# Down projection of a routed Kronecker feed-forward: two-part gather in column halves, spread between the tiles

### What does this kernel compute?

```python
def kmoe(x_flat, W_router, A, B, scale, bias, d_in1, d_in2, d_out1, d_out2, top_k):
    logits = x_flat @ W_router.T
    vals, idx = jax.lax.top_k(logits, top_k)
    probs = jax.nn.softmax(vals, axis=-1)
    xs = x_flat.reshape(-1, d_in1, d_in2)
    Ag = A[idx]
    Bg = B[idx]
    Y = jnp.einsum('nkoi,nij,nkpj->nkop', Ag, xs, Bg)
    out = jnp.einsum('nkop,nk->nop', Y, probs).reshape(-1, d_out1 * d_out2)
    return out * scale + bias
...
h = kmoe(x_flat, W_up, A_up, B_up, scale_up, bias_up, 32, 32, 64, 64, 2)
h = jax.nn.gelu(h, approximate=False)
y = kmoe(h, W_down, A_down, B_down, scale_down, bias_down, 64, 64, 32, 32, 2)
```

### What does the change do?

Each table is split in two operands of 128 rows (high and middle parts stacked in one, the low part over zeros in the other) in place of three block operands. A gather unit is 8 columns of a table, each by two parts and two halves of the PE's columns (x); it fills two PSUM banks, 0 and 1 for A, 2 and 3 for B. A is multiplied by the router's probability as DVE evicts it; ACT evicts B. The tables have two buffers, and the units of a quarter are gathered between the tiles of the quarter before. d1 has 64 rows, by row halves and column halves, and u, d1 and d2 take two tiles at once; ACT and DVE each copy half of u, now without the probability. There is one buffer of u. The one-hot tables, the products that make them and the router's buffers are laid out anew to match. The early steps of the next attention layer stand at pairs 13 and 15.

```diff
 buffers
-        u_bd = lambda t: region_t[:, (t % 2) * 1024:(t % 2) * 1024 + 1024]
+        u_bd = region_t[:, 0:2048]
-        dn_part = [region_x.bitcast(BF16), region_a[:, 12288:16384].bitcast(BF16),
-                   region_r.bitcast(BF16)]
+        dn_hm, dn_lo = region_r[:, 0:2048].bitcast(BF16), region_r[:, 2048:4096].bitcast(BF16)
-        a_bd = region_a[:, 0:8192]
-        b_nat = region_a[:, 8192:12288]
+        a_nat = lambda q: region_a[:, ((q + 1) % 2) * 8192:((q + 1) % 2) * 8192 + 4096]
+        b_nat = lambda q: region_a[:, ((q + 1) % 2) * 8192 + 4096:((q + 1) % 2) * 8192 + 8192]
...
-        ATT1_EARLY = {3: 0, 6: 1}
+        PAIRS = TILES // 2
+        ATT1_EARLY = {13: 0, 15: 1}
+
+        A_UNITS = lambda T: () if T // 4 > 2 or T % 4 == 0 else ((0,), (1,), (2, 3))[T % 4 - 1]
+        B_UNITS = lambda T: (() if T // 4 > 3 else (3,)) if T % 4 == 0 else () if T // 4 > 2 else ((0,), (1,), (2,))[T % 4 - 1]
...
 ScalarE, the split
+            act.wait_ge(xbd_pool, 2 * TILES)
+            act.wait_ge(h_ready, TILES)
+            raw = lambda tb: raw_dn[:, tb * 2048:(tb + 1) * 2048]
+            hm = lambda tb: dn_hm[:, tb * 2048:(tb + 1) * 2048]
+            lo = lambda tb: dn_lo[:, tb * 2048:(tb + 1) * 2048]
+            for tb in range(2):
+                copy(hm(tb), raw(tb)).then_inc(split_act, 1)
+            for tb in range(2):
+                act.wait_ge(split_dve, tb + 1)
+                copy(lo(tb)[0:64, :], raw(tb)[0:64, :]).then_inc(split_act, 1)
+                copy(hm(tb)[64:128, :], raw(tb)[64:128, :]).then_inc(split_act, 1)
+            for tb in range(2):
+                act.wait_ge(split_dve, tb + 3)
+                copy(lo(tb)[0:64, :], raw(tb)[0:64, :]).then_inc(split_act, 1)
...
 VectorE, the split
-            for part in range(2):
-                for x in range(2):
-                    dve.wait_ge(split_act, SPLIT + 2 * part + x + 1)
-                    raw = raw_dn[64 * x:64 * x + 64, :].rearrange("p (m i) -> p m i", m=64)
-                    v = dn_part[part].rearrange("p (m x i) -> p m x i", m=64, x=2)
-                    dve.tensor_tensor(raw, raw, v[64 * x:64 * x + 64, :, x, :], ALU.subtract
-                                      ).then_inc(split_dve, 1)
+            for tb in range(2):
+                dve.wait_ge(split_act, SPLIT + tb + 1)
+                raw = raw_dn[:, tb * 2048:(tb + 1) * 2048]
+                dve.tensor_tensor(raw, raw, dn_hm[:, tb * 2048:(tb + 1) * 2048], ALU.subtract).then_inc(split_dve, 1)
+            for tb in range(2):
+                dve.wait_ge(split_act, SPLIT + 2 * tb + 3)
+                raw = raw_dn[0:64, tb * 2048:(tb + 1) * 2048]
+                dve.tensor_tensor(raw, raw, dn_lo[0:64, tb * 2048:(tb + 1) * 2048], ALU.subtract).then_inc(split_dve, 1)
...
 one-hot tables, a helper that ScalarE calls for x = 0 and VectorE for x = 1
+        def down_one_hot(copy, x):
+            src = banks[:, x, :]
+            yield copy(oh_a_T[:, x * 512:(x + 1) * 512].rearrange("p (s P k) -> p k s P", s=2, k=2),
+                       src.rearrange("p (k s P) -> p k s P", k=2, s=2))
+            for c in range(2):
+                yield copy(oh_b_T[:, c * 512:(c + 1) * 512].rearrange("p (s x u k) -> p x k s u", s=2, x=2, k=2)[:, x],
+                           src.rearrange("p (k s u c) -> p c k s u", k=2, s=2, c=2)[:, c])
...
 ScalarE, the loop of the stage
+            def b_out(q, v):
+                n = 4 * q + v + 1
+                act.wait_ge(db_pe, n)
+                copy(b_nat(q).rearrange("p (S o k) -> p o S k", S=64, k=2)[:, 8 * v:8 * v + 8],
+                     banks[:, 2:4, :].rearrange("p b (r S k) -> p (b r) S k", r=4, k=2)).then_inc(b_ready, 1)
+            for v in range(3):
+                b_out(0, v)
+            for T in range(PAIRS):
+                act.wait_ge(d1_pe, T + 1)
+                if T == 0:
+                    act.wait_ge(split_zero, 2)
+                else:
+                    act.wait_ge(d2_pe, T)
+                copy(u_bd.rearrange("p (m c o) -> p m c o", c=2, o=32)[0:64, :, 0, :],
+                     banks[0:64, 4:6, :].rearrange("p x (m o) -> p (x m) o", o=32)).then_inc(u_act, 1)
+                for v in B_UNITS(T):
+                    b_out(T // 4 + (T % 4 > 0), v)
+                if T in ATT1_EARLY:
+                    attention_step(1, ATT1_EARLY[T])
...
 VectorE, the loop of the stage
+            def a_out(q, v):
+                n = 4 * q + v + 1
+                dve.wait_ge(da_pe, n)
+                pq = prob[:, q * 128:(q + 1) * 128].rearrange("p (S k) -> p S k", k=2)
+                dve.tensor_tensor(a_nat(q).rearrange("p (S o k) -> p o S k", S=64, k=2)[:, 8 * v:8 * v + 8],
+                                  banks[:, 0:2, :].rearrange("p b (r S k) -> p (b r) S k", r=4, k=2),
+                                  spread(pq, 1, 8), ALU.mult).then_inc(a_ready, 1)
+            for v in range(4):
+                a_out(0, v)
+            for T in range(PAIRS + 1):
+                if T < PAIRS:
+                    dve.wait_ge(d1_pe, T + 1)
+                    if T == 0:
+                        dve.wait_ge(split_zero, 2)
+                    else:
+                        dve.wait_ge(d2_pe, T)
+                    dve.tensor_copy(u_bd.rearrange("p (m c o) -> p m c o", c=2, o=32)[64:128, :, 1, :],
+                                    banks[64:128, 4:6, :].rearrange("p x (m o) -> p (x m) o", o=32)).then_inc(u_dve, 1)
+                if T >= 1:
+                    dve.wait_ge(d2_pe, T)
+                    for t in (2 * T - 2, 2 * T - 1):
                         if t >= 4:
-                        dve.transpose(y_r(t), banks[:, 6 + t % 2, 0:128].rearrange(
+                        at = (t % 2) * 128
+                        dve.transpose(y_r(t), banks[:, 6 + (T - 1) % 2, at:at + 128].rearrange(
                             "p (n r b) -> p b n r", n=4, b=4)).then_inc(y_rows, 1)
+                for v in A_UNITS(T):
+                    a_out(T // 4 + 1, v)
+                if T in (8, 9, 11, 12):
+                    k = T - 8 - T // 11
+                    dve.wait_ge(x2, CHUNK * (k + 1))
+                    half_statistics(k, k % 2)
+                if T in (10, 13):
+                    k = 2 * (T // 13)
+                    statistics((k, k + 1), att[1]["stats"], T // 13 + 1, half_done=True)
+                if T in ATT1_EARLY:
+                    attention_step(1, ATT1_EARLY[T])
...
 TensorE, in place of the gather and the tile loop
+            pe.wait_ge(split_act, SPLIT + 8)
+            pe.wait_ge(split_zero, 1)
+            def gather(tb, q, v):
+                if 4 * q + v >= 1:
+                    pe.wait_ge((a_ready, b_ready)[tb], 4 * q + v)
+                oh = (oh_a_T if tb == 0 else oh_b_T).rearrange("p (x f) -> p x f", x=2)
+                for i in range(8):
+                    at = tb * 2048 + (8 * v + i) * 64
+                    for part in range(2):
+                        for x in range(2):
+                            rhs = (oh[:, x, :].rearrange("p (s m) -> p s m", s=2)[:, :, 64 * q:64 * q + 64] if tb == 0 else
+                                   oh[:, x, :].rearrange("p (s x m) -> p s x m", s=2, x=2)[:, :, :, 32 * q:32 * q + 32])
+                            ins = pe.matmul(banks[64 * x:64 * x + 64, 2 * tb + i // 4, (i % 4) * 128:(i % 4 + 1) * 128],
+                                            (dn_hm, dn_lo)[part][:, at:at + 64], rhs,
+                                            start=(part == 0), stop=(part == 1))
+                ins.then_inc((da_pe, db_pe)[tb], 1)
+            def of_token(table, rows, m, k):
+                return table.rearrange("p (s m o k) -> p s m o k", s=2, m=32, k=2)[rows, :, m, :, k]
+            for v in range(4):
+                gather(0, 0, v)
+                if v < 3:
+                    gather(1, 0, v)
+            for T in range(PAIRS + 1):
+                if T < PAIRS:
+                    q = T // 4
+                    if T % 4 == 0:
+                        pe.wait_ge(a_ready, 4 * q + 4)
+                    if T >= 1:
+                        pe.wait_ge(u_act, T)
+                        pe.wait_ge(u_dve, T)
+                    for t2 in range(2):
+                        t = 2 * T + t2
                         ht = by_token(h_all[:, t * 512:(t + 1) * 512])
                         for P in range(2):
+                            for k in range(2):
+                                o = (t2 * 4 + P * 2 + k) * 64
+                                for x in range(2):
+                                    for c in range(2):
+                                        rows = slice(64 * x, 64 * x + 64)
+                                        ins = pe.matmul(banks[64 * c:64 * c + 64, 4 + x, o:o + 64].rearrange("p (s o) -> p s o", s=2),
+                                                        ht[rows, P * 2 + c, k, :],
+                                                        of_token(a_nat(q), rows, (t % 8) * 4 + P * 2 + c, k),
```

(145 more changed lines are left out.)

64 lines of the change are left out of this document (10 added, 54 removed).

### Where does the old version spend its time?

How to read it: one execution, slowest core, us unless ns; L and a number is a source line. 1 busy time by engine, 2 the same in 40 slices (tenths; PEclk the granted TensorE clock), 3 DMA queues, 4 the chain that set the end, 5 groups by cost and what they waited for, 6 DMA issues and landing times. The chain is left out here.

```text
span 544.4 us, 17280 instructions
## 1 busy us (share of the span) xinstructions
PE 436.6 (80%) x7134; PEld 350.0 (64%) x7134; DVE 390.6 (72%) x1010; ACT 312.6 (57%) x616; POOL 227.9 (42%) x457
## 2 busy tenths in 40 slices
PE   1687587737998778794998988889897759999995
PEld 1466464436998778553877777776676536777754
DVE  3678487663767677496897989897786667777732
ACT  2496667344567777667807070644977645566430
POOL 4458855390004344893020103133467226553333
PEclk9998799957999999997999999999999999999998
DMA  6921000000002233002000000002110000000010
GB/s 201 231 71 31 21 0 2 0 1 1 5 5 71 68 105 83 4 1 78 3 2 2 2 3 4 1 2 56 34 47 1 2 0 21 19 20 21 21 39 20
DMA packets 21646, 17.72 MB, mean 33 GB/s; under 512 B 1888, under 2 KB 18656, under 8 KB 21312
## 3 DMA queue, kind: packets, MB, share of 16 engines
q1 hardware_dynamic: 21568, 16.62, 11.4%
HBM read 14.51 MB, written 2.10 MB: 31 GB/s over the span
## 5 line engine op out<-in xcount | busy, mean ns | idle before, releaser
L557 ACT ACTIVATE region_a<-banks 64x512 f32<-64x512 f32 (+2 forms) x74 | 64.2, 949 | 79.2 <-PE banks L1387 57.6
L531 POOL TENSOR_TENSOR region_a<-region_h 128x512 f32<-128x512 f32 x32 | 40.0, 1268 | 43.8 <-DVE region_h L1100 43.6
L499 POOL COPY region_r<-region_x 32x256 f32<-32x256 f32 x64 | 25.2, 394 | 70.7 <-PE banks L1298 67.8
L1387 PE MATMUL banks<-shared,region_x 128*128 128x128 bf16 x256 | 44.7, 219 | 6.4 <-DVE region_a L996 4.8
L1017 DVE TENSOR_TENSOR region_t<-banks,prob 64x512 f32<-64x512 f32 x64 | 44.0, 688 | 4.2 <-PE banks L1409 2.9
L540 POOL TENSOR_TENSOR x_res<-x_res,w_att 128x128 f32<-128x128 f32 x32 | 14.5, 455 | 74.8 <-DVE w_att L1027 74.3
L1387 PE MATMUL banks<-shared,region_r 128*128 128x128 bf16 x256 | 44.7, 219 | 0.0
L1387 PE MATMUL banks<-shared,region_a 128*128 128x128 bf16 x256 | 44.7, 219 | 0.0
L557 ACT ACTIVATE region_h<-banks 128x512 f32<-128x512 f32 (+2 forms) x40 | 29.5, 771 | 17.1 <-PE banks L1509 9.2
L1298 PE MATMUL banks<-region_h,region_r 64*64 64x64 f32 x1024 | 37.8, 217 | 1.8 <-issue 1.8
L1100 DVE SCALAR_TENSOR_TENSOR region_h<-banks,region_h 128x512 f32<-128x512 f32 x32 | 22.1, 691 | 21.7 <-PE banks L1480 13.3
(11 more groups left out here) (212 smaller groups left out, 1264.8 us busy)
## 6 DMA issues: line engine op xcount, KB each, us to landing
x_res<-in_x SPq DMA_DIRECT2D x8, 256.0 KB, 8.6
region_h<-in_ctx SPq DMA_DIRECT2D x8, 256.0 KB, 4.1
region_a<-in_w_down_router SPq DMA_DIRECT2D x16, 128.0 KB, 2.9
region_t<-in_ctx SPq DMA_DIRECT2D x8, 256.0 KB, 2.9
out_x<-x_res SPq DMA_DIRECT2D x8, 256.0 KB, 2.3
region_h<-in_b_up SPq DMA_DIRECT2D x2, 512.0 KB, 7.9
region_h<-in_a_up SPq DMA_DIRECT2D x2, 512.0 KB, 10.8
region_t<-in_a_down SPq DMA_DIRECT2D x8, 128.0 KB, 2.8
```

The costliest lines, as they stand in the source:

```text
L499: pool.tensor_copy(dst, src).then_inc(xbd_pool, 1)
L531: pool.tensor_tensor(h_s(k)[:, part], h1_s[:, part], h2_s[:, part], ALU.add).then_inc(ff["h"], 1)
L557: return act.activation(dst, src, ACT.Copy)
L1387: ins = pe.matmul(banks[:, v % 4, oi * 128:(oi + 1) * 128], part[i][:, tb, 4 * v + oi, :], ohT, start=(i == 0), stop=(i == 2))
```

### How fast was the old version?

| | us |
|---|---|
| median of 3 runs (lowest to highest) | 547.62 (544.31 to 548.95) |
| the profiled execution: its own time, its span | 546.43, 544.4 |
| PE busy (matmul), PEld busy (weight loads) | 436.6 (80%), 350.0 (64%) |
| DVE busy | 390.6 (72%) |
| ACT busy | 312.6 (57%) |
| POOL busy | 227.9 (42%) |

### Did it help?

The edit saved 4.8% of the run time.

| | before | after |
|---|---|---|
| median, us (lowest to highest), 4 runs each | 548.29 (544.31 to 556.67) | 520.97 (520.12 to 526.42) |
| profiled execution: its own time, its span, us | 546.43, 544.4 | 520.83, 519.0 |
| gather's first product to the end of the last second product, us | 259.2 to 377.7 | 252.8 to 348.9 |
| PE, DVE, ACT busy over the span, us | 436.6, 390.6, 312.6 | 413.0, 328.5, 295.3 |

The ratio after to before is 0.9518, 95% interval 0.9474 to 0.9562: 27 us less; the run of 556.67 us, over 1.5% above the fastest of its kernel, counts as a slow one and is not in the ratio. The same lines as in the earlier trace rows, after: the gather (L1391) and the second product (L1443), each with its durations in ns and its first and last start; the first product is L1421.

The account below looks back on a forecast made before the run. PE was to bound the down projection: 76 us of products plus 15 us of waits make 91 us, 27 us less, and a shorter copy chain gives 1 to 2 us more. Forecast 519 us, range 504 to 535.

Parts of the forecast that it names:

- PE and DVE take turns in the stage: Down projection, about 118 us before: tables gathered and evicted first, then PE waits for DVE's u in the tile loop.
- PE's products in the stage come to 76 us after: Down projection after the change: gather 30 us, first product 25 us and second product 21 us of PE work.
- Gather: 30 predicted: Down projection's gather: 1024 products over 64 columns in two halves, 30 us in place of 41 us.
- First product: 25 predicted: d1 in the down projection: 1024 records of 64 rows at 24 ns each, 25 us.
- Second: 21 predicted: d2 in the down projection: keeps its 1024 records, 21 us.
- PE is the bound after, with 15 us of waits: Down projection after: PE's 76 us of products set the time, and 15 us of waits make it 91 us.
- the sum of waits: PE's waits in the stage: first gather's single-buffered banks 4 us, last A units 3 x 2 us, u 5 us.
- The stage shrinks by 27 us: Down projection: 76 us of PE products plus 15 us of waits give 91 us, 27 us less.
- The shorter chain of copies that split the tables ahead of the gather gives 1 to 2 us: Ahead of the down projection's gather: the shorter chain of split copies saves 1 to 2 us more.
- Strongest other way: Gather 55 us without overlap, 16 pairs each waiting 3 us: stage 149 us, kernel about 578 us; chance of slower 0.05.

### Why the prediction came out right

It said 519 us and 521.0 was measured. The main cause, as the traces and runs show it: in the stage of the down projection (from the gather's first product to the end of the last second product) PE's busy time fell from 105.4 to 73.7 us, and at the same time DVE's fell from 104.0 to 51.5, so that both things that had held it by turns became shorter; the stage went from 118.5 to 96.2 us. In the kernel before, about half of the gather's units followed one another at the pace of the evictions (0.88 us apart; 0.87 with a third of the products left out) and the others at that of PE's products (0.67, and 0.45 with a third left out); the tile loop went at the pace of PE's products. Leaving out a third of the gather's products there (13.8 us of PE at full clock) gave 4 us (544.3, ratio 0.9875 to 0.9959); moving half of u from DVE to ACT (21 us of DVE) gave nothing that can be told (546.2 us, ratio 0.993 to 1.0004); both gave 8 us (540.2); both, with the first product over half of its columns, 16 us (532.5 against 548.4). In the three runs with fewer products PE's granted clock in the stage was 0.94, 0.97 and 0.95, against 1.00 before and after the change, so part of what they took off PE came back as slower products (5.0 us of the 13.8 in the first of them); what they would give at full clock was not measured. The changed kernel with its gather put back in blocks took 524.7, and spread between the tiles 521.0, with intervals that overlap: that the spreading itself gave time is not shown.

- *PE and DVE take turns in the stage: the tables are evicted first, and then PE waits for DVE's copy u in the tile loop.* Half right. The runs on the kernel before show two phases with two limits, but u is not the loop's: from tile to tile it is 1.65 us with all of u on DVE and with half of it on ACT, and 1.25 us with the first product halved. PE waited for u 6.4 us in all, in five waits.
- *PE's products in the stage come to 76 us after.* Close, because two errors cancel. Gather: 30 predicted at the 29 ns of the up projection's gather, whose products take 32 of PE's columns in four groups; 31.7 measured (64 products in 1.98 us, 31 ns each). First product: 25 predicted at 24 ns a record, 16 x 1.19 = 19.0 measured, 19 ns a record. Second: 21 predicted, 18.4 busy. The early steps of the next layer, which the sum left out, take some 4.6 us more, so that PE is busy 73.7 us.
- *PE is the bound after, with 15 us of waits.* Half wrong. PE is idle 22.5 us. The step that failed is the sum of waits: the named ones (4 us for the first gather's banks, 6 for the last unit of A ahead of a quarter's first product, 5 for u) came to 10.9 us by the view of waits (2.1, 5.3 and 3.5), and 2.1 us came from the layer behind, but 9.7 us in which PE's stream breaks while it waits for nothing that the profile shows were not in it. And with the two column halves of the gather kept apart, PE had 19.6 us more to do and the kernel took 6.5 us more, so PE's work is not the bound by itself.
- *The stage shrinks by 27 us.* Measured 22.3: the breaks above.
- *The shorter chain of copies that split the tables ahead of the gather gives 1 to 2 us.* Mis-sized: the gather starts 6.5 us earlier, of which the chain from the router's products to the gather gives 6.2. The trace shows why. Before, ACT's two last split copies (7.25 us) stood between the router's logits and the exponential, which began its table load at 252.73 us:

```profile
245.46 7.25 ACT L557 ACTIVATE region_r<-region_t 64x4096 bf16<-64x4096 f32 x2
252.73 1.28 ACT L690 ACT_TABLE_LOAD   x1
```

After, all copies end at 241.9 us, the table is loaded while ACT waits, and the exponential runs at 248.41 us, as soon as DVE has the gap:

```profile
230.24 11.68 ACT L557 ACTIVATE region_r<-region_t 64x2048 bf16<-64x2048 f32 x6 [0.52 <-DVE region_t L984]
...
245.11 1.28 ACT L689 ACT_TABLE_LOAD   x1
248.41 0.20 ACT L689 ACTIVATE egap<-gap 128x4 f32<-128x4 f32 x1 [2.02 <-DVE gap L923]
```

The denominator of the softmax on DVE then starts at 249.23 and not 254.26 us, 5 us earlier; the one-hot and probability products and copies behind it take 1.4 us less, at a granted clock of 1.00 in place of 0.51. This was read from the traces; no run tried it by itself.

- *The rest of the kernel* had no term in the sum. It moved by 3.2 us the other way: the stretch from the stage to the first store took 86.2 us and not 83.0. PE runs the same 430 products there, busy 73.95 against 66.64 us, at a mean granted clock of 0.86 against 0.98. The clock fell to 0.50, the lower level of 1.2 GHz, from about 399 to 423 us; PE had been busy 8.17 us of the 10 from 390 to 400. What made it fall is not shown. These are that stretch and the next one (length; busy times of PE, PEld, DVE, ACT, POOL with their instructions; clock; DMA):

```profile
390.00:400.00 10.00, 8.17 (x54) 6.77 (x54) 6.53 (x24) 6.35 (x19) 6.67 (x6) 0.94 0.00 0
400.00:410.00 10.00, 7.84 (x33) 6.75 (x33) 4.06 (x13) 3.43 (x13) 0.00 (x0) 0.50 0.01 2
```

The kernel before and three of its variants, with 0.98 in that stretch, took 82.8 to 83.0 us for it, and the one with only the third part left out 85.4 us at 0.94; the changed kernel with its column halves kept apart took 89.4 us at 0.87, and with the gather in blocks 84.6 us at 0.96. This holds for the profiled execution, whose mean clock was 0.937 in its 520.83 us. Two others of the changed kernel had 0.959 and 0.955 and took 520.12 and 521.10 us, so it is not shown that the median has these 3 us in it.

- *Strongest other way: the halves do not overlap and every pair waits 3 us for u and the evictions, 48 us in all.* The halves overlap: 64 gather products take 1.98 us with neighbours in different halves and 3.18 us with neighbours in the same half. The waits for u and the evictions are 10.9 us in all.

The total was near in part by luck, because errors cancelled in the profiled execution: the stage came out 5 us longer than predicted and the stretch behind it 3 us, and the chain ahead of it about 5 us shorter.

### What carries over to other kernels?

Where two engines are each almost 90% busy in a stage and wait by turns, look at its phases separately: shortening one engine's work alone gave 0 to 4 us here, and both together 8. The spacing of like pieces shows what paces a phase: when it stays as the products shrink (0.88 and 0.87 us), they do not set it; when it shrinks with them (1.65 and 1.25 us), they do. Compare the granted clock of the stage before you put a saving that is missing down to waits: of 13.8 us taken off PE, 5.0 went into a lower clock. Work off the stage counts too: two copies that stood ahead of a small exponential in an engine's queue held the next stage for 5 us, by the traces.

### What did the runs show of the hardware?

PE's stream breaks in the changed stage. The timeline of PE (L1391 is the gather, L1421 the first product, L1443 the second), with the number of records in each group behind x, and the idle time ahead of it:

```profile
290.28 1.47 PE L1391 MATMUL banks<-shared,region_r 128*64 128x128 bf16 x46
292.74 0.69 PE L1391 MATMUL banks<-shared,region_r 128*64 128x128 bf16 x18 [0.98 <-issue]
293.36 1.20 PE L1421 MATMUL banks<-region_a,region_h 64*64 64x64 f32 x64
294.49 0.86 PE L1443 MATMUL banks<-region_t,region_a 128*32 128x64 f32 x45
296.45 0.53 PE L1443 MATMUL banks<-region_t,region_a 128*32 128x64 f32 x19 [1.10 <-issue]
```

From the break at 292.74 us to the one at 296.45 us lie 18 + 64 + 45 = 127 records of products, each with one of a weight load (a product in fp32 has two records). There are 11 such breaks behind the gather's start, of 0.16 to 1.33 us, in all 9.3 us. Counted in records of products, the ten spacings between them are 127, 128, 127, 382, 127, 255, 381, 127, 128 and 127: each is within one of a multiple of 127. The same holds for the fewer breaks of the two variants of the changed kernel: 764 and 763 with the gather in blocks, and 764, 636 and 127 with the column halves kept apart, each within two of a multiple. 127 products with their weight loads are 254 instructions, and with the one or two semaphore waits that the trace has in PE's queue in each such stretch, 255 to 257. The queue that brings instructions moved in the stage (packets, MB, share of 16 engines):

```profile
q8 instruction: 24, 0.39, 1.7%
```

The Trainium skill (Runtime: NRT & Kernel Launch, Instruction fetch mechanics) says that instructions come in blocks of 16 KiB, 256 instructions, and that crossing a block is mostly hidden. The trace agrees with both sizes: 0.39 MB in 24 packets are 16 KB each, and the breaks lie whole blocks of some 256 instructions apart. If the breaks are the crossing of a block, the hiding does not hold here: they are a tenth of this stage. Idle time of this kind, 9.7 us in the stage with the short break at the gather's start, shrinks where PE takes longer over its instructions: to 2.1 us with the gather in blocks, where PE waits more for other engines, and to 1.9 us with the column halves kept apart, where a gather product takes 50 ns and not 31; in the kernel before, with gather products of 54 ns, it is 0.2 us. That PE outruns the fetch of its instructions fits all of this, but no run changed the fetch alone, and not every block's end shows a break.

Three kinds of product cost nearly the same in a tight row, less the 0.22 us of the last: 64 gather products of 128 rows in bf16 (1.98 - 0.22) / 63 = 28 ns each, the 32 first products of a pair, two records each in fp32 over 64 rows, (1.19 - 0.22) / 31 = 31 ns, and the 32 second products (1.10 - 0.22) / 31 = 28 ns.
